# Cross-attention and routed feed-forward: SyncE waits for the output, masks noted by groups, extra weights asked for four tiles ahead

### What does this kernel compute?

```python
# x (16,100,128), ctx (16,1444,128), mask (16,1,100,1444), all false; 16 heads of 8
q = layernorm(x)
Q, K, V = heads(q @ wq.T + bq), heads(ctx @ wk.T + bk), heads(ctx @ wv.T + bv)
a = where(mask, -inf, Q @ K.T / dk) @ V
r = q + merge(a) @ wo.T + bo
x = x + ln_g * (r - mean(r)) * rsqrt(var(r) + eps) + ln_b
h = layernorm(x)                                    # 1600 tokens
route = softmax(h @ router_w + router_b); best = argmax(route)
for e in range(8):
    a, g = split(h @ w1[e])                         # 128 -> 2 x 512
    y = silu(a) * g @ w2[e]                         # 512 -> 128
    out = where(best == e, y, out)
return x + out * max(route)
```

### What was edited?

SyncE, and not Pool, waits at the end until all output transfers are done; Pool loads the flag for "no more tiles" before its last scatter. On DVE, `shift_x(2)`, `count_x(3)` and `shift_x(3)` come after the first uses of the router parts, the mask notes of groups 1 and 2 are split in two, and tile 4's product precedes the placing of the last group. On ScalarE the last four fixed tiles and the two extra ones form one loop, in which the weights of an extra tile are asked for four tiles ahead, and the transpose of the first extra tile stands in the last fixed tile on TensorE.

```diff
@@ shared
+        def none_left(engine):
+            engine.wait_ge(table_ready, 1)
+            return engine.value_load(experts_i[0:1, WORDS:WORDS + 1], min_val=0, max_val=1)
+
         def more_tiles(engine):
-            engine.wait_ge(table_ready, 1)
-            all_done = engine.value_load(experts_i[0:1, WORDS:WORDS + 1], min_val=0, max_val=1)
-            return engine.If(all_done < 1)
+            return engine.If(none_left(engine) < 1)
@@ sync
+            def all_written(tiles):
+                for n in range(OUTS):
+                    sp.wait_ge(out_written[n], 16 * ((tiles - n + OUTS - 1) // OUTS))
+
             sp.wait_ge(first_row_ready, 1)
             for n in range(EXTRA):
                 load_extra(n)
             with more_tiles(sp):
                 for n in range(EXTRA, EXTRA_MAX):
                     load_extra(n)
+                all_written(TILES_MAX)
+            all_written(TILES)
@@ gpsimd
-            def all_written(tiles):
-                for n in range(OUTS):
-                    pool.wait_ge(out_written[n], 16 * ((tiles - n + OUTS - 1) // OUTS))
...
-            for t in range(TILES):
+            for t in range(TILES - 1):
                 scatter(t)
-            all_written(TILES)
-            with more_tiles(pool):
+            all_done = none_left(pool)
+            scatter(TILES - 1)
+            with pool.If(all_done < 1):
                 for t in range(TILES, TILES_MAX):
                     scatter(t)
-                all_written(TILES_MAX)
@@ scalar
-            for t in range(E, FIXED):
+            for t in range(E, FIXED - 4):
                 silu(t)
-                if t + 1 < FIXED:
-                    keep_h2T(t + 1)
-                if t + 2 < FIXED:
-                    normalise(t + 2)
+                keep_h2T(t + 1)
+                normalise(t + 2)
 
             act_.wait_ge(table_ready, 1)
...
+            for t in range(FIXED - 4, TILES):
+                silu(t)
+                if t + 1 < TILES:
+                    keep_h2T(t + 1)
+                if t + 2 < TILES:
+                    normalise(t + 2)
+                if t + 4 < TILES:
+                    load_extra_weights(t + 4 - FIXED)
...
-            extra_tiles(FIXED, TILES)
             with more_tiles(act_):
@@ vector
             count_x(2)
-            shift_x(2)
-            count_x(3)
-            shift_x(3)
             v.wait_ge(wz_done, 1)
...
             take_parts(0)
+            shift_x(2)
             take_parts(1)
+            count_x(3)
+            shift_x(3)
             take_u(0)
...
-            note_masks(FIRST[1], FIRST[3])
+            note_masks(FIRST[1], FIRST[2])
...
             choose(2)
 
+            note_masks(FIRST[2], FIRST[3])
             place(2)
...
             choose(4)
+            product(4)
             place(4)
             finish(2)
-            product(4)
             finish(3)
@@ tensor
             for t in range(E + 1, FIXED):
-                tile(t, FIXED, fixed)
+                tile(t, TILES, fixed)
...
-            h2T_of(FIXED)
             for t in range(FIXED, TILES):
                 tile(t, TILES, expert_of)
```

### What did one profiled run look like?

The page is one execution under the profiler, slowest core; times in us unless marked ns, Lnnn a source line. Parts: engine busy times, 40 slices in busy tenths (PEclk is TensorE's granted clock), DMA queues, the critical chain, the costliest instruction groups (busy, mean ns, idle before and its releaser), DMA issues. The chain is left out here.

```text
span 148.6 us, 3215 instructions
## 1 busy us (share of the span) xinstructions
PE 127.4 (86%) x1082; PEld 119.6 (80%) x1082; DVE 78.7 (53%) x350; ACT 64.8 (44%) x206; POOL 54.9 (37%) x83
## 2 busy tenths in 40 slices
PE   6989976999999987997995989979999999939800
PEld 2689956999999977896994879969999999929700
DVE  6434532754788628776325886774379343322300
ACT  3046372572959293333737644451343533332100
POOL 4044051000341383277603306737772523420420
PEclk9999999999999999999999999999999999999995
DMA  4999999998679999999624100101620200071000
GB/s 144 343 357 376 311 327 285 388 383 319 259 242 260 409 415 353 280 355 388 266 74 117 29 2 14 35 14 29 159 75 18 71 22 18 7 234 71 18 18 4
DMA packets 11548, 27.83 MB, mean 187 GB/s; under 512 B 1829, under 2 KB 5321, under 8 KB 11528
## 3 DMA queue, kind: packets, MB, share of 16 engines
q1 hardware_dynamic: 8856, 23.23, 46.4%
q10 hardware_dynamic: 1328, 2.67, 5.1%
q0 software_dynamic: 1344, 1.67, 3.8%
HBM read 24.27 MB, written 3.65 MB: 188 GB/s over the span
## 5 line engine op out<-in xcount | busy, mean ns | idle before, releaser
L1086 PE MATMUL bank_g<-ctx_sb 128*128 128x129 f32 x352 | 46.3, 278 | 0.5 <-DMA ctx_sb<-ctx_rows 0.5
L1086 PEld LDWEIGHTS bank_g<-ctx_sb 128*128 128x128 f32 x352 | 42.3, 191 | 0.9 <-DMA ctx_sb<-ctx_rows 0.7
L1221 PE MATMUL bank_g<-h2T,w_sb 128*128 128x128 f32 x288 | 37.2, 276 | 3.2 <-DMA w_sb<-w 1.7
L1221 PEld LDWEIGHTS bank_g<-h2T,w_sb 128*128 128x128 f32 x288 | 34.8, 192 | 3.9 <-issue 2.2
L966 DVE TENSOR_TENSOR actT<-gate_s,bank_g 128x512 f32<-128x512 f32 x18 | 12.3, 685 | 20.5 <-PE bank_g L1221 11.7
L425 POOL DMA_INDIRECT out<-out_sb,slots x16 | 15.6, 976 | 20.4 <-DVE out_sb L975 18.6
L417 POOL DMA_INDIRECT token_rows<-rows,place_i x16 | 16.8, 1049 | 16.7 <-DVE place_i L898 13.4
L583 ACT ACTIVATE gate_s<-bank_g 128x512 f32<-128x512 f32 x18 | 10.7, 595 | 27.7 <-PE bank_g L1221 27.7
L401 POOL TENSOR_SCALAR r_var<-sq_sum 100x4 f32<-100x4 f32 (+1 forms) x5 | 1.0, 199 | 25.1 <-ACT square L544 25.0
L1233 PE MATMUL bank_c<-w_sb,actT 128*128 128x128 f32 (+1 forms) x72 | 9.7, 278 | 0.2 <-issue 0.2
L475 ACT ACTIVATE xln<-x_sb,x_nb,x_rstd 100x128 f32<-100x128 f32 x16 | 6.6, 483 | 7.1 <-DVE x_nb L738 7.1
(11 more groups left out here) (173 smaller groups left out, 198.6 us busy)
## 6 DMA issues: line engine op xcount, KB each, us to landing
ctx_sb<-ctx_rows SPq DMA_DIRECT2D x16, 709.5 KB, 14.8
w_sb<-w SPq DMA_DIRECT2D x8, 512.0 KB, 17.8
mask_sb<-mask SPq DMA_DIRECT2D x8, 282.0 KB
w_sb<-w SPq DMA_DIRECT2D x8, 256.0 KB, 17.0
token_rows<-slots ACTq DMA_DIRECT2D x1, 1584.0 KB, 19.9
slots<-token_rows SPq DMA_DIRECT2D x18, 66.0 KB, 2.0
w_sb<-w ACTq DMA_DIRECT2D x2, 512.0 KB, 3.9
x_sb<-x SPq DMA_DIRECT2D x4, 200.0 KB
```

What stands on the lines that cost most here:

```text
L1086: pe.matmul(to, rows_of[:, c, 0:D], rows_of[:, c, :], start=(c == 0), stop=False)
L1221: last = pe.matmul(bank_g[part][:, c * P:(c + 1) * P], w1_sb[:, t % E, at:at + P], h2T[:, t % 2, :], start=True, stop=True)
```

### How fast was the old version?

| | us |
|---|---|
| median of 3 runs (lowest, highest) | 152.92 (151.42, 152.96) |
| the profiled execution's own time | 150.47 |
| its span in the profile | 148.6 |
| TensorE matmuls busy | 127.4 (86%) |
| TensorE weight loads busy | 119.6 (80%) |
| VectorE busy | 78.7 (53%) |
| ScalarE busy | 64.8 (44%) |
| Pool busy | 54.9 (37%) |

### Faster or slower?

The edit saved 5.0% of the run time.

The changed kernel takes 144.41 us (median; 143.86 to 144.87 in 4 runs), against 152.17 us (150.89 to 152.96) for the kernel before it. The ratio is 0.950, with a 95% interval of 0.941 to 0.959. The ratios here leave out executions that took over 1.5% longer than the fastest of their kernel. The profiled execution took 144.87 us with a span of 143.1 us; before, 150.47 us with a span of 148.6 us.

A forecast was written before the change was run, and what follows sets the result against it. TensorE was taken to bound the kernel nearly throughout, busy 127.4 of 148.6 us. Savings in its idle stretches and after its last matmul summed to 6.9 us: 152.92 - 6.9 = 146.0 us, 8 times in 10 between 143.8 and 148.8.

The forecast's parts named there:

- the early moves: First half, DVE: counting x's later groups later and noting one group's masks at a time shortens TensorE's waits; 2.9 us.
- Extra tiles: At the extra tiles TensorE idles 0.94 us for h and 1.66 us for weights; asking earlier saves 2.2 of 2.6 us.
- Tile 4's product before the placing of the last group of tokens: TensorE's 1.3 us wait for actT goes, late rows arrive some tenths later; 1.2 us saved.
- The end: After Pool's last scatter 6.2 us are left; moving waits and a register load out of Pool saves 0.6 us, a guess.
- counting x later: Router product of x's second group waits 2.1 us for DVE; counting later groups afterwards saves 1.3 us, part paid back at u.
- the masks: Before L1156 TensorE waits up to 1.6 us for u while DVE notes two groups' masks; noting one saves 1.6 us.
- so they add: Each idle stretch lies on TensorE's own order, so the savings there add in full.
- The rival that I named: Slots' round trip through memory takes early gains back, tail gives nothing: near 152.0 us; 0.06 chance for within 1%.

### Why was the prediction right, and which of its terms were not?

The forecast was 146.0 us, between 143.8 and 148.8, and 144.41 us were measured. The main cause of the gain lies behind the first half of the kernel, in three stretches that the traces show one by one: the extra tiles' stretch shrank from 5.77 to 2.79 us, what follows Pool's last scatter from 6.2 to 3.5 us, and the stretch around tile 4's product from 4.40 to 2.93 us. These are 7.2 us. A kernel that keeps all of this and leaves out only the early moves on VectorE took 145.34 us against 152.31 us, which is 7.0 us (7.4 us by the ratio of 0.952).

- *Extra tiles: 2.2 us forecast, 3.0 measured.* The mechanism was right: TensorE waited 0.94 us for h and 1.66 us for weights that ScalarE asked for only at 129.97 us, behind its work on the last fixed tile. They are now asked for at 121.29 and 124.12 us. I had kept 0.4 us back for TensorE's load of the experts' words. No such stop shows: the first extra tile follows in 2.79 us, the spacing of the fixed tiles. With the weights alone asked for late again and the transpose back behind the fixed tiles, the stretch is 5.64 us.
- *Tile 4's product before the placing of the last group of tokens: 1.2 forecast, 1.5 measured.* With the old order TensorE waits 1.34 us for that product, also in a kernel that has the early moves on VectorE; with the new order it doesn't.
- *The end: 0.6 forecast, 2.7 measured.* This term was too small by 2.1 us, because I priced Pool's waits and register load by guess, no row having shown them. With Pool waiting and loading its flag at the end as before, 6.2 us follow the last scatter; with the flag loaded early 5.2 us, in one trace; with SyncE waiting as well 3.5 us. Why a wait for the landing that Pool holds ends the program 1.7 us later than one that SyncE holds was not taken apart.
- *The early moves: 2.9 forecast (1.3 for counting x later, 1.6 for the masks), 1.6 us measured alone, and 0.3 to 0.9 us when taken out of the changed kernel.* The step that failed is that each idle stretch lies on TensorE's own order, "so they add". On TensorE the wait for the router parts did go, and that for u shrank from 1.6 to 0.3 us at its longest. But batch 14's context could be used only from 68.4 us on or later, however early TensorE was there: batch 14 began at 68.45 us after a wait of 2.89 us, against 69.57 us without a wait before, and with the early moves alone at 69.08 us after 2.94 us. The DMA engines' share was 1.01 during the wait. Behind the wait the granted clock was 0.50 for four microseconds, and in these two traces the first half ended 1.7 us later. Filling the wait with matmuls whose result isn't used kept the clock at 1.00 there and brought 143.46 us. Then batch 14 began at 68.69 us and the first tile came at 79.49 us, 0.9 and 0.7 us ahead of the kernel before: by these traces the context's arrival alone leaves 0.7 us of the 2.9, and the lower clock takes another 2.4 us.

Yet the early moves aren't a loss by the time. Alone they gave 0.990 of the kernel before (0.982 to 0.997), about 1.6 us. Taken out of the changed kernel they cost 0.9 us by the medians and 0.3 us by the ratios (0.952 against 0.950), with ranges that overlap. What fits is the clock again: the old order has its own wait, of 2.1 us for the router parts, behind which the clock was 1.00 in one trace (first tile's transpose at 80.17 us) and 0.50 in another (83.45 us). The new order gave 81.3 to 81.9 us, between the two, in four of the five traces that have it with nothing filled in; in the fifth, at 88.1 us, contexts came later still.

The mean granted clock is on record for most executions, and the time goes with it. The kernel before took 150.3 to 150.5 us at 0.988 to 0.989 and 151.2 us or more at 0.939 to 0.978. The changed kernel without the early moves took 143.38 us at 0.989 and 144.6 to 146.5 us at 0.964 to 0.981. The changed kernel itself lies at 0.973 to 0.974 each time, and with its wait filled it took 141.88 us in the one execution at 0.997 and 143.4 to 143.7 us at 0.977. The profiled execution of the kernel before was one of those at 0.989, which is in line with medians that differ by 7.8 us and spans by 5.5. Where the clock fell in executions without a trace isn't shown. So the worth of the early moves is some 0.3 to 1.6 us by the two comparisons, with 0.4 to 2.7 as the interval of the better one; a closer figure stays open.

The rival that I named, that the slots' round trip takes the gain back, did not come: the wait for h before the first tile was 1.27 us before and 1.24 us after. The limit was one step further up, in the context's transfers, which I had not read for their arrival. The two large errors, 2.1 us too little at the end and 1.3 to 2.6 us too much in front, largely cancelled. That the sum came within 1.6 us of the measured time is in that part luck.

### What carries over to other kernels?

Before idle stretches of the busiest engine are added up, look at when the data behind each one arrives: here the time gained ahead of filled transfers came back as a wait of 2.9 us for one of them. The three stretches behind those transfers came out whole. What follows the last store is worth a trace by itself: which engine waits for it, and what that engine still has to load after it.

### What did the runs show of the hardware?

The granted clock fell to 0.50 (1.2 GHz) behind single waits of TensorE of 2.1 to 2.9 us, and to 0.60 in the four microseconds behind one of 1.45 us, while behind one of 1.24 us at the same place it stayed at 1.00; behind the wait of 2.89 us it was back at 1.00 in 76 to 80 us. Behind a wait of 2.1 us it fell in one execution and not in another, so the length of one wait doesn't settle it. The Trainium skill, "TensorE: Matmul & The Clock Gate", Part 1, says that "the default state is throttled, and activity releases the throttle". The trace agrees: eight Gram matmuls took 2.09 us behind the wait, at a granted clock of 0.50, and 1.07 us where other matmuls had filled it, at 1.00.

The context of batch 14 was asked for at 47.84 us, 1.2 us earlier than before, and TensorE could use it 20.57 us later by the chain of waits, while the DMA engines' share was 1.00 to 1.05 in every four microseconds from 48 to 68 us. The Trainium skill, "DMA: Bandwidth & Descriptors", section "Issuing engines are not separate DMA queues", says that transfers run on the same 16 engines whoever starts them; the trace shows those 16 engines filled, and no run here tells the issuing engines apart.
